# First pass of a gated Mamba-style block: three of a sequence's four chunks normalised on ScalarE, one on VectorE

**Trace summary.** The page is one execution under the profiler, slowest core; times in us unless marked ns, Lnnn a source line. Parts: engine busy times, 40 slices in busy tenths (PEclk is TensorE's granted clock), DMA queues, the critical chain, the costliest instruction groups (busy, mean ns, idle before and its releaser), DMA issues.

```text
span 885.4 us, 17052 instructions
## 1 busy us (share of the span) xinstructions
PE 741.4 (84%) x4998; PEld 514.1 (58%) x4999; DVE 672.0 (76%) x1291; ACT 594.7 (67%) x1126; POOL 448.7 (51%) x542
## 2 busy tenths in 40 slices
PE   5555465369898999999999999999999999999984
PEld 4444442157675666666666666665666666666663
DVE  2799977733336888988889798888988889798862
ACT  3478642445557768687776968768687776968741
POOL 5256777810003556455654646546455654645553
PEclk9999997698999999999999999999999999999997
DMA  6566563476765014315052240514314152250410
GB/s 198 193 231 238 185 240 135 136 222 201 223 210 162 13 50 109 89 58 134 30 125 61 87 122 24 134 53 104 91 55 134 35 122 62 84 129 19 111 36 24
DMA packets 76450, 103.29 MB, mean 117 GB/s; under 512 B 10135, under 2 KB 59615, under 8 KB 76349
## 3 DMA queue, kind: packets, MB, share of 16 engines
q1 hardware_dynamic: 68765, 83.74, 32.4%
q0 software_dynamic: 7072, 18.83, 6.7%
q10 hardware_dynamic: 576, 0.26, 0.1%
HBM read 65.45 MB, written 37.36 MB: 116 GB/s over the span
## 4 chain that ended last, share of the span: by engine, by line
PE 51%; ACT 20%; DVE 9%; issue 7%; POOL 6%; DMA 3%; SPq 2%; ACTq 0%; POOLq 0%; DVEq 0%
PE bank L1339 10%; PE bank L1211 9%; PE bank L1206 6%; PE bank L1360 6%; POOL sorted_scratch L431 5%; ACT Em L669 4%; ACT xc L617 3%; PE bank L1353 3%; PE bank L1278 3%; PE bankL L1267 2%; ACT L669 2%; ACT L617 2%; PE bank L1267 2%; DMA ffn_x<-sorted_scratch 2%; ACT xsT L673 2%
## 5 line engine op out<-in xcount | busy, mean ns | idle before, releaser
L939 DVE SCALAR_TENSOR_TENSOR xc<-bank,conv_w_scaled,xc 128x511 f32<-128x511 f32 (+2 forms) x288 | 213.8, 743 | 32.4 <-ACT xc L606 28.8
L522 POOL TENSOR_TENSOR y<-y,sz 128x512 f32<-128x512 f32 x48 | 61.2, 1274 | 173.3 <-DVE y L1078 173.3
L1206 PE MATMUL bank<-xT,w_in 128*128 128x512 f16 x576 | 142.9, 386 | 4.1 <-DVE xc L939 3.2
L1339 PE MATMUL bank<-w_out,y 128*128 128x256 f32 x512 | 123.8, 385 | 5.1 <-DVE BT L1001 4.5
L1339 PEld LDWEIGHTS bank<-w_out,y 128*128 128x128 f32 x512 | 98.0, 192 | 24.6 <-DVE BT L1001 5.3
L673 ACT ACTIVATE xsT<-bank 128x512 f32<-128x512 f32 x64 | 37.9, 593 | 110.0 <-PE bank L1278 109.9
L1206 PEld LDWEIGHTS bank<-xT,w_in 128*128 128x128 f16 x576 | 56.9, 99 | 68.3 <-issue 9.0
L1211 PE MATMUL bank<-xT,w_in 128*128 128x512 f16 x372 | 90.4, 379 | 2.7 <-DVE S L1098 1.1
L606 ACT ACTIVATE xc<-bank,conv_bias_all,conv_w_scaled 128x512 f32<-128x512 f32 x96 | 74.1, 774 | 26.8 <-PE bank L1206 26.6
L478 POOL TENSOR_TENSOR Xw<-xsT,w_all 128x512 f32<-128x512 f32 x48 | 50.1, 1044 | 81.6 <-ACT xsT L673 81.6
L996 DVE SCALAR_TENSOR_TENSOR Em<-Em,bank 128x1024 f32<-128x1024 f32 x64 | 77.6, 1212 | 9.4 <-ACT Em L669 9.4
(11 more groups left out here) (229 smaller groups left out, 1616.6 us busy)
## 6 DMA issues: line engine op xcount, KB each, us to landing
ea_by_channel<-ea_scratch SPq DMA_DIRECT2D x30, 512.0 KB, 7.4
ffn_x<-sorted_scratch SPq DMA_DIRECT2D x72, 128.0 KB, 2.2
gate_scratch<-ffn_gate SPq DMA_DIRECT2D x36, 256.0 KB, 2.5
xg<-in_L_attn_x SPq DMA_DIRECT2D x16, 512.0 KB, 3.8
xT_scratch<-xTs SPq DMA_DIRECT2D x16, 512.0 KB, 3.1
xT<-xT_scratch SPq DMA_DIRECT2D x16, 512.0 KB, 9.9
out<-ob SPq DMA_DIRECT2D x16, 512.0 KB, 10.6
xin<-in_L_attn_x SPq DMA_DIRECT2D x15, 512.0 KB, 3.4
```

Source lines behind the costliest of these rows:

```text
L939: nc.vector.scalar_tensor_tensor(xc[:, b, u, tap:], bank[u % 2][:, 0:SEQ - tap], cws[:, u, TAPS - 1 - tap:TAPS - tap], xc[:, b, u, tap:], ...
L1206: last = mm(bank[u % 2][:, :], wz[:, w, k, DI + u * P:DI + (u + 1) * P], xT[:, b, a, k, :], start=(i == 0), stop=(i == 3 * KT - 1))
L1339: last = mm(bank[3][:, 2 * P:], y[:, c, k, :], wo[:, k, :], start=(k == 0), stop=(k == ZT - 1))
```

**Old kernel.**

| | us |
|---|---|
| median of 3 runs | 884.97 (884.51 to 885.32) |
| the profiled execution's own time | 887.09 |
| its span | 885.4 |
| PE busy | 741.4 (84%) |
| DVE busy | 672.0 (76%) |
| ACT busy | 594.7 (67%) |
| POOL busy | 448.7 (51%) |

**Reference program.**

```python
x = L0_attn_x                                   # (16, 512, 256)
xn = _layernorm(x, axis=-1)
# _L0_attn_ref: layer norm again, in_proj, causal conv of 4 taps, SSD scan in chunks
# of 128, gate by silu(z), RMS norm, out_proj, residual
s = _L0_attn_ref(xn, ...)
# _L0_ffn_ref: expert = argmax(xn @ sign(tile_sigs).T) of 8; out = xn @ W[expert] + b[expert]
g = _silu(_L0_ffn_ref(xn, L0_ffn_tile_sigs, L0_ffn_W, L0_ffn_b))
x = x + s * g
```

**Modification.**

`CPS` is 4. ScalarE normalises chunks 1, 2 and 3 instead of 2 and 3, VectorE chunk 0 alone, and TensorE's wait for ScalarE's chunks stands ahead of chunk 1 instead of chunk 2.

```diff
-ACT_X1 = 2
+ACT_X1 = 3
```

**Predicted.** VectorE has the longest first-pass work, but its rounds need router scores behind TensorE's transposes; ScalarE bounds rounds 6 to 8. Terms +0.6, +1.5, +2.4, +1.8, -0.4 sum to +5.9, taken as 5.6: 890.6 us, range 887.0 to 892.8.

**After the run.** The edit cost 0.51% of the run time.

| | before | after |
|---|---|---|
| median, 20 runs each | 885.15 us (882.9 to 889.83) | 889.95 us (887.58 to 891.91) |
| ratio to before, 95% interval | | 1.0051 [1.0041, 1.0061] |
| the profiled execution's own time | 887.09 | 888.38 |
| its span | 885.4 | 886.6 |
| first pass, first to last round's first x1g on VectorE | 34.36 to 115.26 | 34.58 to 121.02 |

The kernel is slower by half a per cent, some 4.5 us by the ratio.

What follows compares the result with a forecast made beforehand.

Steps and rivals of the forecast that it cites:

- The regular round: First pass: transposes end near 96.0 instead of 95.5 us, scores near 96.6; each such round grows by 0.2 to 0.3 us.
- VectorE's relief: First pass: one x1g operation of about 0.4 us leaves VectorE, which arrives 0.4 us earlier and stands idle.
- ScalarE's own load: First pass: ScalarE's x1g work grows from 1.09 to 1.6 us; its lateness costs in early rounds and during weight conversion.
- The sum: Whole kernel: all terms together give +5.9 us, taken as 5.6 because some slack absorbs a little.
- Rounds 2 and 3: First pass: they inherit ScalarE's lateness and the later ranks, about +1.5 us.
- Rounds 6 to 8: First pass, ScalarE also converting expert weights and the bottleneck: three groups longer by 0.5 us and later transposes, +2.4 us.
- Round 1: First pass: this round waits on ScalarE's evacuation, +0.6 us.
- The remaining rounds: First pass, the other rounds: growth together with two more rank waits, +1.8 us.
- VectorE's waits for the token ranks: First pass: later ranks counted within the +1.5 us of rounds 2 and 3, two more rank waits within the other rounds' +1.8.
- VectorE's last shorter group: End of the first pass: VectorE's shorter last x1g group takes back 0.4 us.
- The delay: From first pass through GpSimd's back-to-back scatters: lateness reaches the feed-forward start and the end nearly whole.
- The strongest way to the other side: First pass: scores and ScalarE stay hidden, 0.4 us saved in some 14 rounds, -5.6 us, 879.4 us; faster by over 0.2%: 0.07.

**Why the prediction was right: the scores, not VectorE's work, set the round.**

The forecast was 890.6 us, slower by 5.6 us; measured were 889.95 us, slower by about 4.5 us by the ratio 1.0051 [1.0041, 1.0061]. The main cause is the order of waits on TensorE: giving ScalarE a third chunk also moved TensorE's only wait for ScalarE's chunks from ahead of the third chunk of four to ahead of the second. Six of the eight transposes, and the router scores behind them, then start only after all three ScalarE chunks, and VectorE, relieved of 0.4 us, idles for the scores: 14.1 us in 16 waits, where it was 4.3 us in 4. With the three chunks left on ScalarE and each announced by itself the time was 885.26 us, 0.9987 [0.9971, 1.0003] of before. VectorE's last round of the first pass then started 0.7 us earlier than before, where the change made it 5.5 us later, both counted from the first round.

Step by step:

- **The regular round (no places found, no weights converted) was forecast to grow by 0.2 to 0.3 us.** Right in direction and nearly in size: one such round went from 5.34 to 5.51 us. The path was as described: three ScalarE chunks in 1.58 us (1.6 forecast), six transposes in 1.54 us (1.5 forecast), scores 0.64 us, then VectorE's copy.
- **VectorE's relief was forecast to be lost to idling.** Right but for the first round: a kernel with the same ScalarE work and the same early wait, but both chunks left on VectorE, took 890.15 us, 1.0045 [1.0031, 1.0058] of before, and from round 2 on its first pass lags as the changed one does, within 0.20 us in every round.
- **The part through ScalarE's own load.** The forecast had the first rounds and those in which ScalarE converts expert weights. An extra ScalarE normalisation a round that nobody reads, with all else as before, brought the time to 1.0024 [1.0009, 1.004] of before and cost 2.35 us of the pass, 0.7 us of it by round 4, 1.5 us from round 6 to 9, and next to nothing after. So the load makes up less than half of the 5.54 us by which VectorE's last round came later; the other 3.2 us come with the earlier wait.
- **The sum was too large.** It had 5.9 us; GpSimd's last power (it gives the last sequence's reciprocal deviations, and the scatters left over follow it on GpSimd) came 4.7 us later when counted from the first round. Two terms were oversized. Rounds 2 and 3 brought 0.85 us instead of 1.5; of these the added ScalarE load alone brought 0.23, and why the forecast had more there was not tested. Rounds 6 to 8 brought 1.95 us instead of 2.4. Round 0, left out of the sum, gained 0.32 us; with both chunks left on VectorE it gained nothing (−0.01). Round 1 then cost 1.06 us and not 0.6: VectorE waited 1.30 us there for ScalarE's evacuation, where it had waited 0.16. The remaining rounds brought 1.6 us (1.8 forecast). VectorE's waits for the token ranks, which the forecast counted among its terms, grew only from 1.6 to 2.1 us in all. VectorE's last shorter group gave back 0.46 (0.4 forecast). So the nearness of the forecast is in part luck: the misses went both ways, and the 0.3 us taken off for slack had no row behind it.
- **The delay was forecast to reach the end nearly whole.** Right by the medians: the last scatter is issued 5.2 us later, and the end comes 4.5 us later by the ratio. The profiled pair alone shows only 1.2 us: the execution of before spent 7.04 us on a feed-forward load that took 2.02 us in that of after.
- **The strongest way to the other side was 0.4 us saved in each of some 14 rounds, 5.6 us in all.** The relief alone, with VectorE's second chunk left out from round 2 on and two chunks on ScalarE as before, gave 0.9965 [0.995, 0.9979], some 3 us: over rounds 6 to 8, where ScalarE converts weights, nothing was gained in the end, and in the others at most 0.5 us a round.

The Trainium skill advises, in Perfetto Trace Analysis, Optimization Strategy, to find the gaps on the engine in question, to name the semaphore that it waits on, and then to make that dependency start sooner. The traces here agree: VectorE's work fell by 0.4 us a round, some 6.5 us in 16 rounds, and its gap before the score copy grew by 9.8 us (from 4.3 to 14.1); making ScalarE's chunks known sooner brought the gap down to 5.9 us.

The Trainium skill says, in Trainium Architecture — The Big Picture, The five engines, in one table, that simple arithmetic doesn't belong on ScalarE and that VectorE is up to about three times as fast per element. For this chunk of 128x256 fp32 the traces show a smaller ratio in the same direction: 0.404 us on VectorE against 0.593 on ScalarE (medians of the kernel before).

**What to carry to other kernels.**

When work moves from one engine to another, look first at which semaphore the consumer waits on and how many items one increment covers: here a constant moved a share of work and, silently, an all-or-nothing wait by one position, and that wait cost more of the pass (3.2 us) than the work did (2.35 us). An engine can be the busiest of a stage and still not set its round, if a result that it needs once a round comes from a path of its own; relieve that path too, or the saving turns into idle time. Price the receiving engine round by round: an addition that is free in most rounds was paid in full where that engine had a second job.

**What the runs showed of the hardware that was not expected.**

TensorE's granted clock made no visible difference to the length of this first pass. These are windows of the kernel with one unread ScalarE normalisation a round and TensorE's wait ahead of the second chunk, both chunks left on VectorE (us; then busy time with counts of PE, PEld, DVE, ACT, POOL, the granted clock, DMA share, GB/s):

```profile
30.00:60.00 30.00, 15.23 (x150) 11.80 (x151) 26.20 (x121) 24.55 (x50) 14.22 (x10) 0.50 0.49 172
60.00:90.00 30.00, 14.37 (x172) 11.55 (x170) 25.58 (x104) 25.00 (x46) 18.33 (x15) 0.50 0.64 226
```

The same of the changed kernel, in one stretch at full clock and one at half:

```profile
60.00:90.00 30.00, 14.81 (x173) 11.97 (x173) 23.71 (x99) 25.42 (x47) 19.67 (x17) 1.00 0.67 243
100.00:110.00 10.00, 4.90 (x62) 3.79 (x60) 8.98 (x29) 7.96 (x17) 7.03 (x6) 0.50 0.54 199
```

A value of 0.50 is the level of 1.2 GHz, 1.00 that of 2.4. The one pass ran at 0.50 from its start, the other at 1.00 to beyond 90 us, and the starts of their rounds, counted from the first, agree within 0.20 us. Six transposes took 1.54 us at 84.40 us, at full clock, and 1.54 us again at 104.76, at half; the 24 small matmuls of the scores took 0.64 us at both places. So the lower clock that the changed kernel shows between 90 and 120 us (0.64, against 1.00 before) is not what made it slower: 4.02 us of its 5.54 us of lag were there by the round that starts at 90.33 us, with the clock at 1.00 until then.
